# Moving the first-pair chains of a two-layer FFN kernel: own tile for the second adapter product, remainder's chain in pair 1, x requested ahead of weights, sums' low parts later

## The chip, the cores and the metric

The kernel runs on one core of a Trainium2 chip. The metric is device time in microseconds (us) of one execution. Five engines work side by side, each through its own list of instructions in order: TensorE (PE in the profile) multiplies matrices, VectorE (DVE) and ScalarE (ACT) work on 128 x 512 tiles, GpSimd (POOL) and SyncE (SP) mostly issue DMAs. They wait for each other by semaphores only.

## The reference, cut to what matters

x is 8 x 256 tokens of 1024 values. A gated FFN with adapters per batch comes first, then a linear layer with 8 experts' adapters, added to x:

```python
gate = x @ W_gate.T + 0.5 * (x @ A_gate[id].T) @ B_gate[id].T     # W_gate, W_up: 2752 x 1024, adapters of rank 16
up   = x @ W_up.T   + 0.5 * (x @ A_up[id].T)   @ B_up[id].T
act  = silu(gate) * up
down = act @ W_down.T + 0.5 * (act @ A_down[id].T) @ B_down[id].T
...                                                               # top 2 of 8 experts, softmax of their gates
out  = x + down @ base_w.T + base_b + 2 * sum_e w_e * (down @ lora_A[e].T) @ lora_B[e].T
```

## The kernel before, in words

The 2048 tokens are four chunks of 512 and go through in two supers of two chunks. In each super 21 pairs (i = 0 to 20) of 128 gate rows and 128 up rows are computed, and 64 remaining rows of each, the remainder. A pair is a 2 x 2 block product (gate and up by two chunks, input halves as the inner index), done with seven products instead of eight: A11, A12, A22 with weight blocks as they are, S1 to S4 with sums of weight blocks. Their right sides are the plain blocks B11, B12, B21, B22 of x and the sums T1 to T4. All values are fp32, split in a rounded high part and a low part (the rest); a product of two 128 x 128 blocks is three matmuls, so a product of a pair is 12 matmuls (4 inner blocks).

The lists are written out by hand. ScalarE's `hi(n)` rounds the weight slab of product n into one of six slots of `w`, VectorE's `lo(n)` computes its low part, and both run five products ahead (LEAD) of TensorE. `hi(op)`, `hi(op + 1)`, ... in pair 0 are the slabs of S3 and A22 of pair 0, then A11, A12, S2, S1, S3 of pair 1. `calc_s1` to `calc_s4` on VectorE make the weight sums from `raw`, which has four slots. The slot of a pair's up weights is free for the next pair's once `lo` of A22 is done, and the one of gate weights once `lo` of S3 is (`unit_free`, `unit_last_op`); SyncE waits for that and issues the DMA.

In pair 0 there are extra chains. Before it, `adapters` on TensorE gives x times the A matrices in two banks (t = 0 and 1, one for each chunk). ScalarE rounds that (`p_high`), VectorE takes the low part (`p_low`), both in the tile `phl`; TensorE multiplies it by `cgu` (`t_lora`, 4 matmuls); ScalarE and VectorE bring the result to `r_mv` (`r_high`, `r_low`), and `lora` adds B times `r_mv` to each product sum (semaphore `r_ready`). The remainder's own chain is: 4 `lora` matmuls on its banks, silu on ScalarE (`rem_silu_part`), times up on VectorE, high part, low part, and two matmuls with the down adapters' last tile (`adn[:, FT, t]`).

`copied` counts ScalarE's copies of a bank into X, Y and Z (the tile `ev`), of which TensorE needs one ahead of S2, one ahead of S3 and one ahead of A22, since these go on in the same bank. `gate_tail` on VectorE then gates the pair. In super 0 VectorE also computes T1 to T4 itself (`x_sums_first`), and `x_plain` and `x_sum` split them. The `id` values of the batches are read by SyncE with register loads ahead of the adapters' DMAs.

Of the kernel before, what the change touches and what calls it, by code (L numbers as in the profile page):

```python
# [136 lines left out]
def build(nc, w_stream, a_gu, a_dn, b_gu, b_dn, lora_b, to_split, kept, x_t, idx, out):  # L137
# [5 lines left out]
    with ctx:  # L143
# [23 lines left out]
        stage = sb("stage", [P, 2, 2, TOK], f32r)  # L167
        t_tmp = sb("t_tmp", [P, 4, TOK], fp32)
        t3_raw = at("t3_raw", [P, HK, TOK], fp32, stage_at)
# [23 lines left out]
        idf = sb("idf", [1, 2, BATCH], fp32)  # L193
        assert place[0] <= 229344, place
# [157 lines left out]
        def _(sp):  # L352
# [165 lines left out]
            x_plains(0, 1)  # L518
            gate_up(0, 0)
            x_plains(0, 2)  # L520
            sp.dma_start(to_split_sb[:], to_split).then_inc(const_full, 16)
            sp.dma_start(kept_sb[:], kept).then_inc(const_full, 16)
            b_group(0, 0, which[0])
            x_plains(0, 3)
# [111 lines left out]
        def _(ae):  # L636
# [61 lines left out]
            def p_high(s, t):  # L698
                ae.wait_ge(slab_used, s * OPS + O_AGU + t + 1)
                rnd(phl[:, 0], ps_p[t][:]).then_inc(p_hi, 1)  # L700
# [9 lines left out]
            def act_high(s, i, t):  # L710
                n = FT * s + i
                ae.wait_ge(gated, 3 * n + (3 if t else 1))
                if i >= 1:
                    ae.wait_ge(pdn_done, s * ENTRIES + i + 1 if i > 1 else s * ENTRIES + 2)
                else:
                    ae.wait_ge(t_ready[T3], HK * (s + 1))
# [12 lines left out]
            def rem_silu_part(t):  # L729
                dst = Y[1] if t else X[1]  # L730
                return ae.activation(dst[0:64, :], ps_rem[t][0:64, :], ACT.Silu)

            hi(0)
            hi(1)
            x_plains(0, 0)
# [3 lines left out]
            for g in (T2, T1, T4):  # L739
                x_sum(0, g, 0)  # L740
            hi(4)
            x_plains(0, 2)
            for g in (T2, T1, T4):
                x_sum(0, g, 1)
            hi(5)
            x_plains(0, 3)
            x_sum(0, T2, 2)
            x_sum(0, T2, 3)
            x_sum(0, T1, 2)
            x_sum(0, T1, 3)  # L750
# [3 lines left out]
            rnd(gw[:, :, 0:EXPERTS], eight(to_split_sb[:, C_GATE:C_GATE + KT * EXPERTS], EXPERTS)).then_inc(const_hi, 1)  # L754

            for s in range(SUPERS):
# [10 lines left out]
                hi(at0 + 7)  # L767
                hi(at0 + 8)
                if s == 0:
                    x_sum(0, T4, 2)  # L770
                    x_sum(0, T4, 3)
                for i in range(FT):
                    op = at0 + O_GU + 7 * i + LEAD
                    n = FT * s + i
                    if i == 0:
                        p_high(s, 0)
                    hi(op)
# [8 lines left out]
                    if s > 0 and i == 0:  # L786
                        ae.wait_ge(stored[0], 16 * 2 * s * RES_USES[0])
# [7 lines left out]
                    if i == 0:  # L795
                        r_high(s, 0)
                        p_high(s, 1)
# [7 lines left out]
                    if i == 0:  # L805
                        r_high(s, 1)
# [39 lines left out]
                    if i == 0:  # L846
                        for t in range(2):
                            ae.wait_ge(rem_gated, 2 * s + t + 1)
                            ae.wait_ge(r_ready, 3 * s + 2)
                            rnd(phl[0:64, t], (Y[1] if t else X[1])[0:64, :]).then_inc(rem_hi, 1)  # L850
# [61 lines left out]
                for t in range(2):  # L912
# [3 lines left out]
                    for b in range(2 * (KT + 1)):  # L916
# [7 lines left out]
                        if b == 4:  # L924
                            ae.wait_ge(gap_ready, c + 1)
                            ae.activation(wt[:, 1], wt[:, 0], ACT.Exp).then_inc(exp_done, 1)
                        if b == 8:
# [21 lines left out]
        def _(ve):  # L949
# [100 lines left out]
            def sums_odd(s, fp):  # L1050
                n = FT * s + 2 * fp + 1
                step = 4 * (PAIRS * s + fp)
                ve.wait_ge(gated, 3 * n + 3)
# [49 lines left out]
            def p_low(s, t):  # L1103
                ve.wait_ge(p_hi, 3 * s + t + 1)
                low_part(phl[:, 1], ps_p[t][:], phl[:, 0]).then_inc(p_ready, 1)
# [37 lines left out]
            ve.tensor_scalar(idc[:], idf[:, 0], 0.0, float(IDS - 1), ALU.max, ALU.min).then_inc(id_step, 1)  # L1143
            lo(0)
            lo(1)
            x_sums_first(0)
# [5 lines left out]
            for g in (T2, T1, T4):  # L1152
                x_sum(0, g, 0)
            lo(4)
            x_sums_first(2)
            x_plains(0, 2)
            for g in (T2, T1, T4):
                x_sum(0, g, 1)
            lo(5)
            calc_s1(0, 0)  # L1160
            x_sums_first(3)
            x_plains(0, 3)
            calc_s2(0, 0)
            x_sum(0, T2, 2)
            x_sum(0, T2, 3)
            calc_s4(0, 0)
            x_sum(0, T1, 2)
            x_sum(0, T1, 3)
            ve.wait_ge(const_hi, 1)
            low_part(gw[:, :, EXPERTS:], eight(to_split_sb[:, C_GATE:C_GATE + KT * EXPERTS], EXPERTS), gw[:, :, 0:EXPERTS])\  # L1170
                .then_inc(const_ready, 1)

            for s in range(SUPERS):
# [11 lines left out]
                calc_s3(s, 0)  # L1185
                if s > 0:
# [3 lines left out]
                lo(at0 + 7)  # L1190
                lo(at0 + 8)
                if s == 0:
                    x_sum(0, T4, 2)
                    x_sum(0, T4, 3)
                for i in range(FT):
# [4 lines left out]
                    if i == 0:  # L1200
                        p_low(s, 0)
# [565 lines left out]
```

## Time and profile before

| | us |
|---|---|
| median of 3 runs | 1631.59 |
| lowest, highest | 1630.62, 1634.38 |
| profiled execution, its own time | 1632.01 |
| its span, first to last instruction | 1630.2 |
| TensorE busy | 1595.7 |
| VectorE busy | 1051.6 |
| ScalarE busy | 685.7 |
| mean granted TensorE clock | 0.998 |

Times in a trace count from the start of the span. "Idle before" is the time an engine stood still just ahead of a row, with the engine, tile and line that released it behind the arrow. Where a row holds several instructions (x12), its time is from the first's start to the last's end. The durations of matmuls overlap, so the distance of starts is what counts.

### The profile page before, as it was taken

What the parts mean: (1) busy time and instruction counts of PE and PEld (TensorE: products, weight loads), DVE (VectorE), ACT (ScalarE), POOL (GpSimd) and SP (SyncE); (2) the same over time, 40 slices, a digit from 0 to 9 for tenths busy, and PEclk for the clock granted to TensorE, in tenths of its full rate; (3) what the DMA queues carried; (4) which work ended last, traced back from release to release, by engine and by line L of the source; (5) the groups of instructions that cost most, each with busy time, mean ns of one, the idle gap of its engine ahead of it and who ended that gap; (6) DMA issues with size and microseconds to landing.
All of it is one profiled execution on the core that took longest, in us unless ns stands there. A gap on an engine that the chain in (4) does not pass through costs nothing.

```text
span 1630.2 us, 19850 instructions
## 1 busy us (share of the span) xinstructions
PE 1595.7 (98%) x7004; PEld 1298.4 (80%) x7004; DVE 1051.6 (65%) x1725; ACT 685.7 (42%) x1210; POOL 144.3 (9%) x241
## 2 busy tenths in 40 slices
PE   5899999999999999999998999999999999999999
PEld 4688888888887888877886888888888788888777
DVE  8766666666668986554547666666666787555442
ACT  5534444434445454343335434444434454444321
POOL 0000000000000132001100000000000000000011
PEclk9999999999999999999999999999999999999999
DMA  5333333333357655545543333333333754335342
GB/s 195 104 104 108 101 108 103 105 110 104 111 195 245 205 188 178 174 158 179 193 144 105 109 106 105 107 110 110 111 110 110 245 181 149 109 118 168 97 162 84
DMA packets 92613, 224.39 MB, mean 138 GB/s; under 512 B 12578, under 2 KB 14754, under 8 KB 92514
## 3 DMA queue, kind: packets, MB, share of 16 engines
q1 hardware_dynamic: 74994, 165.69, 32.1%
q0 software_dynamic: 17520, 57.42, 9.6%
q8 instruction: 56, 0.92, 0.2%
q14 instruction: 43, 0.35, 0.1%
HBM read 173.78 MB, written 49.28 MB: 137 GB/s over the span
## 4 chain that ended last, share of the span: by engine, by line
PE 93%; DVE 4%; DMA 1%; issue 1%; ACT 0%; SPq 0%; DVEq 0%; ACTq 0%
PE bank L1429 93%; DVE xr L951 1%; DMA raw<-in_w_stream 1%; DVE w L951 1%; DMA x_tile<-in_x_t 0%; DVE phl L951 0%; PE bank L1662 0%; DVE r_mv L1100 0%; DVE adn L951 0%; DVE x_tile L1016 0%; DVE ev L1263 0%; DVE ev L1118 0%; DVE ev L1247 0%; DVE x_tile L1011 0%; ACT w L638 0%
## 5 line engine op out<-in xcount | busy, mean ns | idle before, releaser
L1429 PE MATMUL bank<-xr,w 128*128 128x512 f32 x6232 | 1461.5, 391 | 25.3 <-DVE xr L951 18.1
L1429 PEld LDWEIGHTS bank<-xr,w 128*128 128x128 f32 x6232 | 1172.4, 188 | 279.5 <-issue 20.3
L951 DVE TENSOR_TENSOR w<-raw,w 128x512 fp32r<-128x512 f32 (+1 forms) x266 | 180.8, 682 | 214.1 <-ACT w L638 213.8
L638 ACT ACTIVATE w<-raw 128x512 fp32r<-128x512 f32 (+1 forms) x266 | 164.3, 621 | 251.7 <-PE bank L1429 247.2
L951 DVE TENSOR_TENSOR w<-s_tmp,w 128x512 fp32r<-128x512 f32 x168 | 115.5, 688 | 192.1 <-ACT w L638 192.1
L638 ACT ACTIVATE ev<-bank 128x512 f32<-128x512 f32 x142 | 83.9, 597 | 256.7 <-PE bank L1429 256.6
L638 ACT ACTIVATE w<-s_tmp 128x512 fp32r<-128x512 f32 x168 | 104.9, 626 | 118.5 <-PE bank L1429 60.3
L951 DVE TENSOR_TENSOR xr<-x_tile,xr 128x512 fp32r<-128x512 f32 x216 | 152.0, 723 | 1.2 <-ACT xr L638 1.2
L638 ACT ACTIVATE xr<-x_tile 128x512 fp32r<-128x512 f32 x216 | 129.5, 617 | 8.6 <-DVE x_tile L1014 5.3
L951 DVE TENSOR_TENSOR w<-x_tile,w 128x512 fp32r<-128x512 f32 x100 | 73.8, 738 | 79.0 <-ACT w L638 78.0
L638 ACT ACTIVATE w<-x_tile 128x512 fp32r<-128x512 f32 x100 | 63.2, 632 | 142.8 <-PE bank L1429 142.8
L1429 PE MATMUL bank<-r_mv,b_st 128*128 128x512 f32 x208 | 69.5, 390 | 1.4 <-DVE r_mv L1100 1.4
L844 ACT ACTIVATE ev<-ev 128x512 f32<-128x512 f32 x42 | 26.5, 632 | 90.4 <-DVE ev L1263 90.4
L951 DVE TENSOR_TENSOR stage<-ev,stage 128x512 fp32r<-128x512 f32 x84 | 57.4, 685 | 0.0
L638 ACT ACTIVATE stage<-ev 128x512 fp32r<-128x512 f32 x84 | 52.7, 627 | 8.1 <-DVE ev L1118 6.1
L1238 DVE TENSOR_TENSOR ev<-ev,bank 128x512 f32<-128x512 f32 x42 | 28.9, 688 | 30.4 <-PE bank L1429 30.4
L1429 PEld LDWEIGHTS bank<-r_mv,b_st 128*128 128x128 f32 x208 | 38.9, 188 | 10.2 <-DVE r_mv L1100 2.2
L1429 PE MATMUL bank<-stage,adn 128*64 128x512 f32 x168 | 45.5, 392 | 1.1 <-DVE stage L951 1.1
L630 POOL DMA_DIRECT2D out<-ev x31 | 16.7, 541 | 303.6 <-DVE ev L1133 303.4
L573 POOL DMA_DIRECT2D op_d<-ev x20 | 11.0, 549 | 351.8 <-DVE ev L1118 304.3
L586 POOL DMA_DIRECT2D op_d<-t_tmp x60 | 32.4, 540 | 87.6 <-DVE t_tmp L1055 73.1
L1133 DVE SCALAR_TENSOR_TENSOR ev<-bank,kept_sb,ev 128x512 f32<-128x512 f32 x32 | 23.8, 748 | 23.6 <-PE bank L1429 21.7
(117 smaller groups left out, 896.7 us busy)
## 6 DMA issues: line engine op xcount, KB each, us to landing
raw<-in_w_stream SPq DMA_DIRECT2D x122, 512.0 KB, 3.8
x_tile<-op_d SPq DMA_DIRECT2D x140, 256.0 KB, 2.7
op_d<-t_tmp POOLq DMA_DIRECT2D x80, 256.0 KB, 3.0
op_d<-ev POOLq DMA_DIRECT2D x60, 256.0 KB, 2.3
x_tile<-in_w_stream SPq DMA_DIRECT2D x60, 256.0 KB, 3.9
raw<-in_w_stream SPq DMA_DIRECT2D x56, 256.0 KB, 3.7
b_raw<-in_b_gu SPq DMA_DIRECT2D x88, 128.0 KB, 2.6
x_tile<-in_x_t SPq DMA_DIRECT2D x32, 256.0 KB, 6.3
```

Source lines behind the costliest of these rows:

```text
L573: pool.dma_start(op_d[s, fp, A11], X[0]).then_inc(op_stored[A11], 16)
L586: pool.dma_start(op_d[s, fp, ph], t_tmp[:, k - 1]).then_inc(op_stored[ph], 16)
L630: pool.dma_start(out[c, m], res[m % RES]).then_inc(stored[m % RES], 16)
L638: return ae.activation(dst, src, ACT.Copy)
L844: ae.activation(Y[i % 2], Y[i % 2], ACT.Silu).then_inc(silu_done, 1)
L951: return ve.tensor_tensor(dst, src, high.bitcast(fp32), ALU.subtract)
L1133: ve.scalar_tensor_tensor(res[m % RES], ps_out[m][:], bias_sb[:, m:m + 1], res[m % RES], ALU.add, ALU.add).then_inc(out_evac, 1)
L1238: ve.tensor_tensor(y, y, ps_e[:], ALU.add).then_inc(summed, 1)
L1429: return pe.matmul(ps, left, right, start=start, stop=stop, skip_group_check=True)
```

## The change

- SyncE requests x's tiles of each quarter ahead of the weights: quarter 0 ahead of the remainder's weights, quarter 1 ahead of the register loads, and the pair's gate and up weights between quarters 2 and 3 and behind them.
- In the start of super 0 the splitting of T2, T1 and T4 is taken out from between the quarters and put behind them, T1's and T4's behind the first `r_low`.
- The second adapter product has a tile of its own, `phl2`, in the upper half of `t_tmp`. Both `p_high` stand together, `r_high(s, 0)` ahead of `hi(op)`, and `r_high(s, 1)` behind `hi(op + 4)`. On TensorE `t_lora(0)` stands ahead of S4, `t_lora(1)` behind the first `lora`, and the wait for its result is ahead of the `lora` that follows S3.
- The remainder's four `lora` matmuls stand behind S3, its silu at pair 0's end, its gating and splitting in pair 1, its two matmuls in pair 2. Its tiles are in `t_tmp` instead of X and Y.
- A silu on one column is done at the start and once in super 0's last part, so that the table is loaded there and not in pair 0.

Tiles and SyncE's first requests:

```diff
+        phl2 = at("phl2", [P, 2, TOK], f32r, t_tmp_at + 2 * TOK * 4)
+        rem_act = [t_tmp[0:64, 2 + t] for t in range(2)]
...
             sp.dma_start(ids[:], idx).then_inc(idx_full, 16)
+            x_plains(0, 0)
             unit(0, U_REM, w_stream[W_REM])
-            x_plains(0, 0)
+            x_plains(0, 1)
             sp.wait_ge(id_step, 4)
             which[0] = adapters(0)
             agu_unit(0, which[0])
-            x_plains(0, 1)
-            gate_up(0, 0)
             x_plains(0, 2)
+            unit(0, gate_unit(0), w_stream[W_GU])
+            x_plains(0, 3)
```

ScalarE in pair 0:

```diff
-                    if i == 0:
+                    if i == 0 and s > 0:
                         p_high(s, 0)
+                        p_high(s, 1)
+                        r_high(s, 0)
                     hi(op)
...
                     rnd(X[i % 2], ps_a[i % 2][:]).then_inc(copied, 1)
                     if i == 0:
-                        r_high(s, 0)
-                        p_high(s, 1)
                         x_sum(s, T3, 2)
...
                     hi(op + 2)
-                    if i == 0:
-                        r_high(s, 1)
+                    if i == 1:
+                        for t in range(2):
+                            ae.wait_ge(rem_gated, 2 * s + t + 1)
+                            rnd(phl[0:64, t], rem_act[t]).then_inc(rem_hi, 1)
...
                     hi(op + 4)
                     if i == 0:
-                        ae.wait_ge(rem_done, s + 1)
-                        if s > 0:
-                            ae.wait_ge(stored[1], 16 * 2 * s * RES_USES[1])
-                        rem_silu_part(0)
-                        rem_silu_part(1).then_inc(rem_silu, 1)
+                        r_high(s, 1)
```

VectorE ahead of pair 0:

```diff
                 lo(at0 + 7)
+                if s == 0:
+                    r_low(0, 0)
+                    for kk in range(HK):
+                        x_sum(0, T1, kk)
                 lo(at0 + 8)
+                calc_s3(s, 0)
                 if s == 0:
-                    x_sum(0, T4, 2)
-                    x_sum(0, T4, 3)
+                    for kk in range(HK):
+                        x_sum(0, T4, kk)
```

TensorE in pair 0:

```diff
                     if i == 0:
-                        product(s, i, S4, ps_c, B22, True)
                         pe.wait_ge(const_hi, 1)
                         t_lora(0)
+                        product(s, i, S4, ps_c, B22, True)
                     pe.wait_ge(copied, 3 * n + 1)
                     product(s, i, S2, a, T2, False, t_ready[T2])
                     if i == 0:
                         pe.wait_ge(r_ready, 3 * s + 1)
-                        t_lora(1)
                     pe.wait_ge(b_ready, B_STEPS * s + i + 2)
                     lora(s, i + 1, 0, 0, ps_d).then_inc(g1_done, 1)
+                    if i == 0:
+                        t_lora(1)
...
+                    if i == 0:
+                        pe.wait_ge(r_ready, 3 * s + 2)
                     lora(s, i + 1, 1, 0, ps_c).then_inc(g2_done, 1)
+                    if i == 0:
+                        for t in range(2):
+                            for which in range(2):
+                                last = lora(s, 0, t, which, ps_rem[t])
+                        last.then_inc(rem_done, 1)
```

Three places show how the lists move. First ScalarE in super 0, around the copy of A11's and A12's sum into X (`ev<-bank`, the first of the `copied` counts). `phl` and `phl_112` (`phl2`) are the adapter products, `x_tile_86` to `_97` T1 and T4, `t_raw` T3. Before:

```order
L638 ACTIVATE phl<-bank 128x512 [waits slab_used]
L638 ACTIVATE w<-s_tmp 128x512 [waits s_ready,slab_used]
L638 ACTIVATE xr<-t_raw 128x512 [waits t_calc_t3,slab_used]
L638 ACTIVATE xr<-t_raw 128x512 [waits t_calc_t3]
L638 ACTIVATE ev<-bank 128x512 [waits const_ready,slab_used]
L638 ACTIVATE r_mv<-bank 64x256 [waits zeroed,t_done]
```

And now:

```order
L643 ACTIVATE r_mv<-bank 64x256 [waits zeroed,t_done]
L643 ACTIVATE r_mv<-bank 64x256 x3
L643 ACTIVATE xr<-x_tile_86 128x512 [waits t_calc_t1]
...
L643 ACTIVATE xr<-x_tile_97 128x512 [waits t_calc_t4]
L643 ACTIVATE w<-s_tmp 128x512 [waits s_ready,slab_used]
L643 ACTIVATE xr<-t_raw 128x512 [waits t_calc_t3,slab_used]
L643 ACTIVATE xr<-t_raw 128x512 [waits t_calc_t3]
L643 ACTIVATE ev<-bank 128x512 [waits const_ready,slab_used]
```

The copy now stands behind the first `r_mv` step and behind T1's and T4's high parts. The slab rounded just ahead of T3 is S3's (`w<-s_tmp`).

Next VectorE from the low parts of pair 0's last slabs (`w<-raw` x2 are A22's and pair 1's A11) to the second `r_low` (`r_mv`, L1100 before, L1109 now). Before:

```order
L951 TENSOR_TENSOR w<-raw,w 128x512 [waits hi_done] x2
L1100 SCALAR_TENSOR_TENSOR r_mv<-r_mv,kept_sb,bank 64x256 [waits r_hi]
L1100 SCALAR_TENSOR_TENSOR r_mv<-r_mv,kept_sb,bank 64x256 x3
L976 TENSOR_TENSOR s_tmp<-raw 128x512 [waits slab_ready,raw_full3]
L1231 TENSOR_TENSOR ev<-ev,bank 128x512 [waits g1_done,copied]
```

And now:

```order
L959 TENSOR_TENSOR w<-raw,w 128x512 [waits hi_done] x2
L984 TENSOR_TENSOR s_tmp<-raw 128x512 [waits slab_ready,raw_full3]
L1249 TENSOR_TENSOR ev<-ev,bank 128x512 [waits g1_done,copied]
L990 TENSOR_TENSOR s_tmp<-s_tmp,raw 128x512 [waits s_ready,raw_full2]
L959 TENSOR_TENSOR w<-raw,w 128x512 [waits hi_done]
L1256 TENSOR_TENSOR ev<-ev,bank 128x512 [waits slab_used,copied]
L959 TENSOR_TENSOR w<-s_tmp,w 128x512 [waits hi_done]
L1109 SCALAR_TENSOR_TENSOR r_mv<-r_mv,kept_sb,bank 64x256 [waits r_hi]
```

The second `r_low` moved from ahead of `calc_s1` of pair 1, which waits for that pair's up weights (`raw_full3`), to six instructions behind it.

Last TensorE from A12 of pair 0 to the `lora` behind S2. Before:

```order
L1429 MATMUL bank<-xr,w 128x512 [waits slab_ready]
L1429 MATMUL bank<-xr,w 128x512 x11
L1429 MATMUL bank<-phl,cgu 128x512 [waits p_ready,const_hi]
L1429 MATMUL bank<-phl,cgu 128x512 x3
L1429 MATMUL bank<-xr,w 128x512 [waits t_ready_t2,slab_ready,copied]
...
L1429 MATMUL bank<-phl,cgu 128x512 [waits p_ready,r_ready]
L1429 MATMUL bank<-phl,cgu 128x512 x3
L1429 MATMUL bank<-r_mv,b_st 128x512 [waits b_ready]
```

And now:

```order
L1439 MATMUL bank<-phl,cgu 128x512 [waits p_ready,const_hi]
L1439 MATMUL bank<-phl,cgu 128x512 x3
L1439 MATMUL bank<-xr,w 128x512 [waits slab_ready]
L1439 MATMUL bank<-xr,w 128x512 x11
L1439 MATMUL bank<-xr,w 128x512 [waits t_ready_t2,slab_ready,copied]
...
L1439 MATMUL bank<-r_mv,b_st 128x512 [waits b_ready,r_ready]
L1439 MATMUL bank<-phl_112,cgu 128x512 [waits p_ready]
L1439 MATMUL bank<-phl_112,cgu 128x512 x3
```

`t_lora(0)` changed places with S4, and `t_lora(1)` with the `lora` matmul.

## Rows read from the trace of the kernel before

**Rows 1.** The page: busy times, and the chain that ended last by engine

```profile
PE 1595.7 (98%) x7004; PEld 1298.4 (80%) x7004; DVE 1051.6 (65%) x1725; ACT 685.7 (42%) x1210; POOL 144.3 (9%) x241
...
PE 93%; DVE 4%; DMA 1%; issue 1%; ACT 0%; SPq 0%; DVEq 0%; ACTq 0%
```

**Rows 2.** The chain, its longest piece: start, us, what

```profile
74.72 411.49 PE bank L1429 x1804
```

**Rows 3.** Timeline of TensorE, super 0: start, us, instructions, idle before

```profile
33.34 14.56 PE L1429 MATMUL bank<-xr,w 128*128 128x512 f32 x56 [3.14 <-DVE xr L951]
47.74 1.07 PE L1429 MATMUL bank<-phl,cgu 128*128 128x512 f32 x4
...
53.27 1.17 PE L1429 MATMUL bank<-phl,cgu 128*128 128x512 f32 x4 [1.74 <-DVE phl L951]
...
58.07 1.19 PE L1429 MATMUL bank<-r_mv,b_st 128*128 128x512 f32 x4 [0.69 <-DVE r_mv L1100]
...
63.73 3.04 PE L1429 MATMUL bank<-xr,w 128*128 128x512 f32 x12 [1.50 <-ACT ev L638]
...
74.72 4.61 PE L1429 MATMUL bank<-xr,w 128*128 128x512 f32 x12 [2.06 <-ACT ev L638]
```

**Rows 4.** Timeline of TensorE, the same places in super 1

```profile
851.14 1.07 PE L1429 MATMUL bank<-phl,cgu 128*128 128x512 f32 x4
...
867.23 3.04 PE L1429 MATMUL bank<-xr,w 128*128 128x512 f32 x12 [1.58 <-ACT ev L638]
...
878.23 3.02 PE L1429 MATMUL bank<-xr,w 128*128 128x512 f32 x12 [2.06 <-ACT ev L638]
```

**Rows 5.** Windows: length, busy PE, PEld, DVE, ACT, POOL, clock, DMA share, GB/s

```profile
10.00:20.00 10.00, 7.42 (x21) 5.44 (x22) 9.93 (x19) 7.80 (x16) 0.00 (x0) 1.00 1.03 359
...
35.00:36.00 1.00, 1.00 (x4) 0.81 (x3) 1.00 (x3) 0.00 (x0) 0.00 (x0) 0.50 0.00 0
...
76.00:77.00 1.00, 1.00 (x4) 0.81 (x3) 0.99 (x3) 0.61 (x2) 0.00 (x0) 0.50 0.80 94
...
875.00:880.00 5.00, 2.94 (x14) 2.10 (x13) 4.83 (x8) 3.30 (x6) 0.54 (x1) 1.00 0.23 88
```

**Rows 6.** Timeline of VectorE, super 0

```profile
8.38 0.69 DVE L1011 TENSOR_TENSOR x_tile<-x_tile,x_tile 128x512 f32<-128x512 f32 x1 [1.60 <-DMA x_tile<-in_x_t]
...
17.21 4.30 DVE L951 TENSOR_TENSOR xr<-x_tile,xr 128x512 fp32r<-128x512 f32 x7
...
50.44 1.96 DVE L1100 SCALAR_TENSOR_TENSOR r_mv<-r_mv,kept_sb,bank 64x256 fp32r<-64x256 f32 x4 [4.34 <-ACT r_mv L638]
...
54.24 1.29 DVE L951 TENSOR_TENSOR w<-raw,w 128x512 fp32r<-128x512 f32 x2
...
59.50 0.69 DVE L976 TENSOR_TENSOR s_tmp<-raw 128x512 f32<-128x512 f32 x1 [1.48 <-DMA raw<-in_w_stream]
```

**Rows 7.** Timeline of ScalarE: the copy into X, the first `r_high`, the table load

```profile
43.22 0.58 ACT L638 ACTIVATE ev<-bank 128x512 f32<-128x512 f32 x1
48.85 1.55 ACT L638 ACTIVATE r_mv<-bank 64x256 fp32r<-64x256 f32 x4 [5.06 <-PE bank L1429]
...
57.19 1.28 ACT L818 ACT_TABLE_LOAD   x1
60.94 0.63 ACT L818 ACTIVATE ev<-ev 128x512 f32<-128x512 f32 x1 [2.47 <-DVE ev L1231]
```

**Rows 8.** Timeline of ScalarE, super 1: eight high parts of T2 and T4

```profile
841.59 4.26 ACT L638 ACTIVATE xr<-x_tile 128x512 fp32r<-128x512 f32 x8
```

**Rows 9.** Timeline of VectorE, super 1

```profile
849.23 0.69 DVE L951 TENSOR_TENSOR phl<-bank,phl 128x512 fp32r<-128x512 f32 x1
...
853.84 1.96 DVE L1100 SCALAR_TENSOR_TENSOR r_mv<-r_mv,kept_sb,bank 64x256 fp32r<-64x256 f32 x4 [2.11 <-ACT r_mv L638]
...
857.64 1.29 DVE L951 TENSOR_TENSOR w<-raw,w 128x512 fp32r<-128x512 f32 x2
...
863.00 0.69 DVE L976 TENSOR_TENSOR s_tmp<-raw 128x512 f32<-128x512 f32 x1 [1.59 <-DMA raw<-in_w_stream]
```

More of the change, by code:

```diff
@@ L846, in _ @@
                     if i == 0:
[L847 to L850, printed above, removed]
+                        ae.wait_ge(rem_done, s + 1)
+                        rem_silu_part(0)
+                        rem_silu_part(1).then_inc(rem_silu, 1)
                 op_high(s, 0)
@@ L1219, in _ @@
                     lo(op + 2)
-                    if i == 0:
-                        r_low(s, 1)
-                    elif i % 2 == 0:
+                    if i == 1:
+                        for t in range(2):
+                            ve.wait_ge(rem_hi, 2 * s + t + 1)
+                            low_part(phl[64:P, t], rem_act[t], phl[0:64, t]).then_inc(rem_ready, 1)
+                    if i > 0 and i % 2 == 0:
                         sums_last(s, i // 2 - 1)
-                    else:
+                    elif i > 0:
                         sums_even(s, i // 2)
@@ L1243, in _ @@
                     if i == 0:
-                        for t in range(2):
-                            ve.wait_ge(rem_silu, s + 1)
-                            r = (Y[1] if t else X[1])[0:64, :]
-                            ve.tensor_tensor(r, r, ps_rem[t][64:P, :], ALU.mult).then_inc(rem_gated, 1)
+                        r_low(s, 1)
                     lo(op + 5)
@@ L1270, in _ @@
                         calc_s4(s, i + 1)
-                    if i == 0:
-                        for t in range(2):
-                            ve.wait_ge(rem_hi, 2 * s + t + 1)
-                            low_part(phl[64:P, t], (Y[1] if t else X[1])[0:64, :], phl[0:64, t]).then_inc(rem_ready, 1)
                 d0 = at0 + O_D
@@ L1501, in t_lora @@
                     pe.wait_ge(p_ready, 3 * s + t + 1)
+                    q = phl2 if t else phl
                     for which in range(2):
-                        mm(ps_t[t][which][:], cgu[:, which], phl[:, 0], start=True)
-                        last = mm(ps_t[t][which][:], cgu[:, which], phl[:, 1], stop=True)
+                        mm(ps_t[t][which][:], cgu[:, which], q[:, 0], start=True)
+                        last = mm(ps_t[t][which][:], cgu[:, which], q[:, 1], stop=True)
                     last.then_inc(t_done, 1)
@@ L1529, in _ @@
                     product(s, i, S1, ps_e, T1, True, t_ready[T1])
[L1530 to L1542 removed]
+                    if i == 1:
+                        pe.wait_ge(rem_gated, 2 * s + 2)
+                        pe.wait_ge(adn_ready, 2 * s + 2)
+                    elif i == 2:
+                        pe.wait_ge(rem_ready, 2 * s + 2)
+                        for t in range(2):
+                            last = mm(ps_pd[t][0:64, :], adn[:, FT, t], phl[:, t])
+                        last.then_inc(pdn_done, 1)
+                    if i > 0:
                         pe.wait_ge(act_ready, 2 * n)
```

108 lines of the change are left out of this document (52 added, 56 removed).

## The prediction

> **What bounds the kernel now.** I read the page first: TensorE is busy 98% of the span and holds 93% of the chain that ended last [rows 1]. The chain's longest piece runs from pair 1 of super 0 without a break, 1804 matmuls in 411.49 us, or 0.228 us each [rows 2]. The change touches none of these matmuls, so only the places count at which TensorE stands still. Its timeline shows them in the first pairs. In super 0: 1.74 us ahead of the second adapter product, 0.69 ahead of the remainder's `lora`, 1.50 ahead of A22, 2.06 ahead of S2 of pair 1 [rows 3]. Super 1 repeats the last two with 1.58 and 2.06 [rows 4]. Ahead of that lies the start: TensorE is fed by VectorE, which waits for x's first quarter until 8.38 us and then has no pause that matters until 46 [rows 6]. Last the windows for the clock: it is at 1.2 GHz in the stretch after the 3.14 us pause and again after the 2.06 us pause of super 0, but at 2.4 GHz after the equal pause of super 1 [rows 3 to 5]. Such a drop costs 1.6 us if matmuls fill it: twelve of them took 4.61 us at 74.72 and 3.02 at 878.23; with the matmuls just behind I take 1.7. Two drops are in the profile, and only the second lies on the path.
>
> The sum is made against the profiled execution's own time, 1632.01 us (span 1630.2 and 1.8 around it), which is 0.4 above the median of the runs, 1631.59.
>
> **Units.** VectorE's 128x512 operations start 0.60 us apart: seven end after 4.30, the last one's tail overlapping [rows 6]. ScalarE's start 0.53 apart, 4.26 for eight [rows 8]. `r_high` takes 1.55 and begins 1.1 after `t_lora` begins; `r_low` takes 1.96 [rows 3, 6, 7]. Weights were taken up by VectorE at 59.50, and the `lo` that freed their slot was the first of the two at 54.24, so it ended at about 54.85: 4.6 us from slot to use [rows 6].
>
> **Super 0, the start.** x's first quarter (four tiles of 256 KB) no longer has the remainder's 512 KB ahead of it, 1.4 us of transfer at 359 GB/s [rows 5], and is issued 0.4 us sooner; I take it 1.6 earlier, at 6.8 (bounds 0 and 1.9). But the two weight slabs' low parts, which VectorE did while it waited for x, now come behind the first sums: 10 operations bring it to 13.0, the four halves of the adapters' weights (1.43, as now) to 14.45, and the eight of quarter 1 to 19.4. Now that end is at 17.21 + 4 x 0.60 = 19.6 [rows 6]: nearly nothing is won so far. Then it is: with T2, T1 and T4 taken out of the quarters, VectorE is done with quarter 3 at 29.9, and TensorE's own work sets the pace, 59 matmuls from 19.4, 13.5 us, to 32.9. Before it was 33.34 + 20 x 0.228 and a clock drop, 39.6 [rows 3]. So TensorE enters pair 0 some 6.7 us sooner. The adapters' DMAs stand 1 MB of x later in SyncE's list; if they land after 13 us, all of this slips by as much.
>
> **Super 0, pair 0.** What is late next is VectorE's queue, which still has all the split sums to do. A11 and A12 end at 38.4, `t_lora(0)` at 39.3, the first `r_high` at 40.95, `r_low` at 42.95. Behind it stand 16 operations (T1 x4, the slab of S1, `calc_s3`, T4 x4, the slab of S3, T3 x4, the slab of A22): 9.65 us, to 52.6, against 54.85 now. The gain of 6.7 has shrunk to 2.3. TensorE feels it at once: S4 ends at 42.05, but the copy into X, at 43.22 now with 4.5 us to spare [rows 7], is behind S3's rounding, which waits for `calc_s3` (46.55). Rounding, two T3 parts and the copy bring it to 48.7. TensorE stands still 6.7 us there. This costs nothing in the sum, as the chain through VectorE is later still: pair 1's up weights arrive 4.6 behind 52.6, at 57.2.
>
> From there: `calc_s1`, the sum into X, `calc_s2` (1.85), ScalarE's rounding of S2's slab behind the silu (0.65), `r_high` (1.6) and `r_low` (2.0), 6.1 us, to 63.3. S3 ended at about 59.35, so TensorE waits 4.0 us for `r_ready`. One `lora` and the remainder's four take 1.2, and A22 begins at 64.5, against 63.73 now. From it to S2 of pair 1 are 38 matmuls, 8.7 us, to 73.2. The 2.06 us wait there is for the copy of A11's sum, which now stands behind the remainder's chain. With that chain moved behind, following the engines from `rem_done` (b entry, down adapters' split, last sum, silu, `calc_s4`, gating, one high part) gives a copy at 73.1. So the wait is gone, by a hair. S2 begins at 73.2 instead of 74.72: -1.5. The clock drop that followed it, 1.7, goes as well.
>
> The remainder's gating and splitting (four operations, 2.5 us) fall into pair 1. There VectorE is some 2.5 us busier, and nothing that TensorE asks for in pair 1 is nearer than 3 us by the same walk: 0. The table load, 1.28 us at 57.19, lay in ScalarE's wait until 60.94 [rows 7]: 0. The two copies of it in super 0's last part meet a ScalarE with idle time, 0 (at worst 1.3).
>
> **Super 1.** Here x is long loaded and the move gains nothing at the start. A11 began at 851.14 - 36 x 0.228 = 842.9, A12 ends at 848.4 [rows 4], and `t_lora(0)`, now ahead of S4, asks for `p_low(0)`, which ends at 849.9 as before, since only `calc_s3` changed places in front of it [rows 9]: 1.5 us of waiting. It begins at 850.0, 1.1 earlier than now, so `r_low` does too (852.7), but behind it VectorE has six operations up to A22's slab where it had four: 858.3, the time that it has now (857.64 and 0.6) [rows 9]. The weights come at 863.0 as now. Then the 6.1 us from above: `r_low` ends at 869.2, and A22 begins at 870.4 instead of 867.23 [rows 4], +3.2. The 2.06 wait goes: +1.1 at S2 of pair 1. TensorE's pauses here are 1.5, 1.2 (copy into X) and 4.9 (`r_ready`).
>
> **The clock.** The two new pauses ahead of the remainder, 4.0 and 4.9 us, are longer than either that was followed by a drop [rows 3, 5]. What follows them is worked off on the path. I take one whole drop, 1.7, in super 1 and half of one, 0.9, in super 0, where part may pass while TensorE still waits. Bounds: 0 (the pause at 876 was followed by none) and two drops in each, 6.8. The drop after the 6.7 us pause costs nothing, for the 4.0 us pause absorbs it.
>
> The Trainium skill (TensorE: Matmul & The Clock Gate, section HAM oscillation — how this bites in real kernels) says that each wait between bursts that is long enough puts the array back to half rate, so that the next burst starts cold every time. By it both supers pay a whole drop, 1633.3 instead of 1632.5; of this trace's pauses of 2 to 3 us two of three were followed by one.
>
> **Sum:** 1632.0 - 1.5 - 1.7 + 1.1 + 2.6 = 1632.5 us.
>
> **Rivals.** (1) The second adapter's result waits behind pair 1's weights, and the clock falls twice over in each super, because TensorE is at 1.2 GHz again right after the first drop: 1632.0 - 2.1 + 6.8 = 1636.7. For it: pauses of 4 to 5 us and the 1.2 GHz stretches after shorter ones. Against it: no row shows two drops in a row. It decides, as a loss that can be measured, once the drops cost 5.0 in all (1634.9 - 1629.9). (2) The clock holds at the new pauses, and x's first quarter or the adapters' weights come 1 to 2 us sooner than I take them: 1632.0 - 2.1 = 1629.9, down to 1628. For it: super 1's pause without a drop. Against it: bandwidth is full from 10 to 20 us [rows 5]. (3) The change does what its parts aim at, since the postponed sums fit in VectorE's former 4.34 us gap [rows 6] and neither copy nor `r_ready` is late: the pauses of pair 0 and 1 (6.0 and the drop's 1.7, and 6.1 in super 1) go, 1632.0 - 13.8 = 1618.2. Against it: 16 operations behind `r_low` in a queue that runs in order. (4) It doesn't do what it says: the wait for the weights behind A22's slab is the same and all else hides in it, with a drop as before: 1632.
>
> **Chances.** Forecast 0.45, rival 1 0.23, rival 2 0.17, rival 3 0.07, rival 4 0.08. A difference under 0.2% (3.3 us) can't be told from none. Against the median the bounds are 1628.3 and 1634.9. The forecast with its clock term at 0 to 5 spans 1630 to 1635, nearly all in between; rival 1 lies mostly above, rival 2 about half below, with rival 3. That gives faster 0.19, same 0.56, slower 0.25. The range, 1626.5 to 1637, leaves out rival 3 and rival 1's upper end.
>
> **What would show it.** TensorE's timeline: adapters' end at about 33 us; a pause of 6 to 7 us ahead of S2 in super 0, released by ScalarE's `ev`; a pause of 4 to 5 us released by `r_mv` in both supers between S3 and the remainder's four; no pause ahead of S2 of pair 1; in super 1 one of 1.5 us ahead of `phl`. VectorE's first x sum near 6.8, and its `calc_s1` at 57 and at 863. The prediction is wrong if the pause ahead of the remainder's four is under 2 us, if S2 of pair 1 in super 1 begins before where it does now relative to A11, or if pauses appear beyond pair 1.

## The result

The changed kernel takes 1636.26 us (median of 11 executions, 1634.15 to 1638.28), the kernel before 1631.59 (11 executions, 1629.51 to 1634.38). The ratio is 1.0029, with a 95% interval of 1.0022 to 1.0037: 4.7 us or 0.29% slower, clear of what the measurement can tell. The profiled execution took 1634.96 us, with a span of 1633.1 and a mean granted clock of 0.994; for the kernel before these are 1632.01, 1630.2 and 0.998.

The timeline of TensorE in super 0 of the changed kernel (start, us, instructions, idle before) answers to [rows 3]:

```profile
18.35 21.14 PE L1439 MATMUL bank<-xr,w 128*128 128x512 f32 x92 [1.43 <-DVE xr L959]
39.32 1.07 PE L1439 MATMUL bank<-phl,cgu 128*128 128x512 f32 x4
40.23 2.88 PE L1439 MATMUL bank<-xr,w 128*128 128x512 f32 x12
50.14 5.29 PE L1439 MATMUL bank<-xr,w 128*128 128x512 f32 x12 [7.04 <-ACT ev L643]
...
64.72 2.04 PE L1439 MATMUL bank<-r_mv,b_st 128*128 128x512 f32 x5 [2.69 <-DVE r_mv L1109]
66.55 3.94 PE L1439 MATMUL bank<-xr,w 128*128 128x512 f32 x12
70.33 0.62 PE L1439 MATMUL bank<-r_mv,b_st 128*128 128x512 f32 x2
70.78 8.32 PE L1439 MATMUL bank<-xr,w 128*128 128x512 f32 x36
```

And in super 1, which answers to [rows 4]:

```profile
849.79 1.17 PE L1439 MATMUL bank<-phl,cgu 128*128 128x512 f32 x4 [1.47 <-DVE phl L959]
...
854.92 3.01 PE L1439 MATMUL bank<-xr,w 128*128 128x512 f32 x12 [1.21 <-ACT ev L643]
...
868.91 2.50 PE L1439 MATMUL bank<-r_mv,b_st 128*128 128x512 f32 x5 [4.40 <-DVE r_mv L1109]
871.20 4.34 PE L1439 MATMUL bank<-xr,w 128*128 128x512 f32 x12
...
875.83 8.32 PE L1439 MATMUL bank<-xr,w 128*128 128x512 f32 x36
```

The reader is to see three things. The first products run without a break from 18.35, and the first adapter product starts at 39.32, 8.4 us sooner than before (2.7 of them because it now stands ahead of S4's twelve matmuls). Then TensorE stands still 7.0 us for ScalarE's copy into X. And the five `lora` matmuls with `r_mv` wait 2.7 and 4.4 us for VectorE. The 36 matmuls in one row (A11, A12 and S2 of pair 1) show that the pause of 2.06 us ahead of S2 is gone in both supers. S2 of pair 1 starts 24 matmuls into that row, at 76.2 and 881.3; before it was 74.72 and 878.23.

The windows (length, busy PE, PEld, DVE, ACT, POOL, clock, DMA share, GB/s) show the price behind the pauses, as [rows 5] did for before:

```profile
64.00:66.00 2.00, 1.28 (x4) 1.09 (x5) 1.95 (x4) 0.00 (x0) 0.00 (x0) 0.83 0.00 0
66.00:68.00 2.00, 2.00 (x6) 1.54 (x6) 0.48 (x1) 1.15 (x3) 0.00 (x0) 0.50 0.00 0
...
866.00:868.00 2.00, 0.00 (x0) 0.00 (x0) 1.58 (x4) 1.95 (x5) 0.00 (x0) 0.86 0.01 4
...
870.00:872.00 2.00, 2.00 (x6) 1.58 (x5) 0.18 (x1) 0.50 (x1) 0.00 (x0) 0.50 0.03 8
872.00:874.00 2.00, 2.00 (x6) 1.55 (x5) 1.81 (x4) 1.68 (x5) 0.00 (x0) 0.50 0.00 0
```

A clock of 0.50 is 1.2 GHz. There a window of 2 us touches six matmuls, where the same window of experiment 2, at a clock of 1.00, touches eleven. By the share in the first window of each, the clock fell at 65.3 in super 0, just after the five `lora` matmuls had begun, and at 867.4 in super 1, still in the pause. In super 1 the stretch is about twice as long as the one at 76 us before: A22 takes 4.34 us, and the five `lora` matmuls ahead of it 2.50 instead of 1.3.

VectorE's timeline in super 0 answers to [rows 6]:

```profile
6.88 0.69 DVE L1019 TENSOR_TENSOR x_tile<-x_tile,x_tile 128x512 f32<-128x512 f32 x1 [3.75 <-DMA x_tile<-in_x_t]
...
13.63 1.43 DVE L959 TENSOR_TENSOR w<-raw,w 128x256 fp32r<-128x256 f32 x4 [0.52 <-ACT w L643]
...
53.04 0.68 DVE L959 TENSOR_TENSOR w<-raw,w 128x512 fp32r<-128x512 f32 x1
...
58.49 0.69 DVE L984 TENSOR_TENSOR s_tmp<-raw 128x512 f32<-128x512 f32 x1 [2.73 <-DMA raw<-in_w_stream]
...
62.70 1.96 DVE L1109 SCALAR_TENSOR_TENSOR r_mv<-r_mv,kept_sb,bank 64x256 fp32r<-64x256 f32 x4 [0.40 <-ACT r_mv L643]
```

A22's slab is done at 53.7, pair 1's weights are taken up at 58.49 and the second `r_low` starts six operations later, at 62.70. TensorE has waited for it since 62.0.

### The profile page after: what moved, and what is told of

Its sections match the earlier page's. It is cut to its first block, busy times and chain, and to the rows that moved or that the text cites. A ratio compares the mean times of both kernels' runs of the same rounds, so it can differ in the third digit from the quotient of the medians.

```text
span 1633.1 us, 19845 instructions
## 1 busy us (share of the span) xinstructions
PE 1597.4 (98%) x7004; PEld 1301.2 (80%) x7004; DVE 1052.2 (64%) x1725; ACT 685.2 (42%) x1211; POOL 143.7 (9%) x241
## 4 chain that ended last, share of the span: by engine, by line
PE 94%; DVE 3%; issue 1%; DMA 1%; ACT 1%; SPq 0%; ACTq 0%; DVEq 0%
PE bank L1439 94%; DVE xr L959 1%; DMA raw<-in_w_stream 1%; DVE r_mv L1109 0%; DVE w L959 0%; ACT r_mv L643 0%; PE bank L1675 0%; SPq L403 0%; DMA raw<-in_a_gu 0%; ACT w L643 0%; DVE stage L959 0%; SPq L358 0%; PE bank L1681 0%; DVE ev L1133 0%; DVE ev L1249 0%
```

## The experiments

All are timed in five rounds beside the kernel before, whose median was 1631.3 to 1631.7 in each of them.

**1. The second `r_high` and `r_low` back ahead of the weights.**

On ScalarE in pair 0 of the changed kernel:

```diff
                     hi(op + 3)
+                    if i == 0:
+                        r_high(s, 1)
...
                     hi(op + 4)
-                    if i == 0:
-                        r_high(s, 1)
```

And on VectorE:

```diff
                     lo(op + 2)
+                    if i == 0:
+                        r_low(s, 1)
...
                     lo(op + 4)
...
-                    if i == 0:
-                        r_low(s, 1)
```

> The changed kernel with only the second r_high and r_low moved ahead of what waits for pair 1's up weights: r_high(s, 1) behind hi(op + 3), ahead of the wait for the first sum, and r_low(s, 1) ahead of calc_s1. Theory A (the pause at r_ready and the clock drops behind it are the whole loss): the pauses of 2.7 and 4.4 us ahead of the remainder's four matmuls go, A22 then waits for the copy into Z for about 1 us, S2 of pair 1 begins near 72 instead of 76.2 us and in super 1 some 6 us sooner; 8 to 10 us less, about 1627. Rival B (the wait for pair 1's weights only moves to the next consumer, A22's copy): under 2 us less, 1634 to 1636.

Measured: 1626.94 us (1626.66 to 1629.41), ratio to before 0.9972 (0.996 to 0.9983). That is 9.3 less than the changed kernel. TensorE's timeline, super 0 and super 1:

```profile
18.52 22.70 PE L1439 MATMUL bank<-xr,w 128*128 128x512 f32 x92 [1.81 <-DVE xr L959]
41.06 1.07 PE L1439 MATMUL bank<-phl,cgu 128*128 128x512 f32 x4
...
51.88 5.33 PE L1439 MATMUL bank<-xr,w 128*128 128x512 f32 x12 [7.04 <-ACT ev L643]
...
65.39 3.01 PE L1439 MATMUL bank<-xr,w 128*128 128x512 f32 x12 [0.45 <-ACT ev L643]
...
865.78 3.03 PE L1439 MATMUL bank<-xr,w 128*128 128x512 f32 x12 [1.71 <-ACT ev L643]
```

The pause at `r_ready` is gone, and A22 waits 0.45 and 1.71 us for the copy into Z. The 7.04 us ahead of S2 of super 0 stay. Theory A holds, the rival falls.

One thing differs for another reason. The first adapter product starts at 41.06 here and at 39.32 in the changed kernel, although the lists are the same up to there: the 92 matmuls ahead take 22.70 us instead of 21.14. Between 20 and 22 us the granted clock is 0.50 in this trace and 1.00 in the changed kernel's, so this is a clock drop that comes in some executions only. The first adapter product is 1.7 us later by it, and it may be why this execution took 1628.71, 1.8 above the median. Four executions took 1626.7 to 1626.9 and three 1628.2 to 1629.4.

**2. Matmuls into an unused bank in the pause.**

```diff
                     if i == 0:
+                        pe.wait_ge(summed, 3 * n + 1)
+                        for _ in range(8 if s == 0 else 14):
+                            mm(ps_d[:], cgu[:, 0], phl[:, 0], start=True, stop=True)
                         pe.wait_ge(r_ready, 3 * s + 2)
```

> The changed kernel with 8 (super 0) and 14 (super 1) matmuls into an unused bank in the pause ahead of r_ready, 1.8 and 3.2 us of work that delays nothing; no chain is altered. Theory A (clock): TensorE is busy in the pauses, the 1.2 GHz stretches behind them are gone or halved, 3 to 5 us less, 1631 to 1633. Rival (the drops come whatever fills the pause, or cost nothing on the path): within 1 us of the changed kernel, 1636.

Measured: 1631.91 us (1630.25 to 1634.12), 4.35 less than the changed kernel, with 22 matmuls more. TensorE's timeline in super 1, and a window behind it:

```profile
847.64 1.16 PE L1439 MATMUL bank<-phl,cgu 128*128 128x512 f32 x4 [1.48 <-DVE phl L959]
...
862.23 3.33 PE L1439 MATMUL bank<-phl,cgu 128*128 128x512 f32 x14
866.62 1.42 PE L1439 MATMUL bank<-r_mv,b_st 128*128 128x512 f32 x5 [1.06 <-DVE r_mv L1109]
867.88 2.91 PE L1439 MATMUL bank<-xr,w 128*128 128x512 f32 x12
```

```profile
870.00:872.00 2.00, 2.00 (x11) 1.65 (x10) 1.97 (x5) 0.32 (x1) 0.00 (x0) 1.00 0.30 53
```

Counted from the first adapter product (847.64 here, 849.79 in the changed kernel), the wait for `r_mv` ends where it ended, but behind it the five matmuls take 1.42 instead of 2.50 us and A22 2.91 instead of 4.34, at a clock of 1.00. So the clock drops behind the two pauses are worth 4.35 us in the medians (4.7 between the profiled executions), nearly the whole difference to before; no chain was touched. Theory A holds.

**3. Super 1's first adapter product behind S4 as before.** For s > 0, `t_lora(0)` stands behind S4, `r_high(s, 0)` behind the copy into X and `r_low(s, 0)` behind the first two T3 parts.

```diff
+                    if i == 0 and s > 0:
+                        product(s, i, S4, ps_c, B22, True)
                     if i == 0:
                         pe.wait_ge(const_hi, 1)
                         t_lora(0)
+                    if i == 0 and s == 0:
                         product(s, i, S4, ps_c, B22, True)
```

> The changed kernel with super 1's first adapter product as before: t_lora(0) behind S4, first r_high behind the copy into X, first r_low behind the first two T3 parts; super 0 is as changed. Theory A (the pauses of 1.5 and 1.2 us in super 1 hide in the wait for r_ready, since A22's slab is ready only 0.6 us sooner): 0 to 0.7 us less. Rival (they lie on the path): 2.7 us less, 1633.6.

Measured: 1634.82 us (1633.41 to 1636.38), 1.4 less than the changed kernel, between the two. TensorE's timeline in super 1:

```profile
857.50 0.50 PE L1441 MATMUL bank<-r_mv,b_st 128*128 128x512 f32 x1 [0.92 <-DVE r_mv L1110]
...
869.95 2.50 PE L1441 MATMUL bank<-r_mv,b_st 128*128 128x512 f32 x5 [5.58 <-DVE r_mv L1110]
```

The time is 0.7 more than theory A's upper end and 1.2 short of the rival. The pauses of 1.47 and 1.21 us give way to one of 0.92, and the wait at `r_ready` grows from 4.40 to 5.58: most of what was saved is waited for again. A little more than A22's earlier slab (0.6) was gained; the medians, with ranges that overlap, don't settle the rest.

**4. The start alone**, on the kernel before: the order of requests, and the splitting of T2, T1 and T4 behind the quarters, with T1's and T4's around `lo(at0 + 8)`.

> The kernel before with only the start changed: x requested ahead of weights and the sums' low parts behind the quarters. Pair 0's chains stay as before. Theory A (TensorE enters pair 0 some 6 us sooner, but VectorE's queue gives back all but about 1.7 us at A22's slab): 1.5 to 2 us less than before, 1629.5 to 1630; with a pause of 4 us ahead of the first adapter product. Rival (the earlier entry is worth what it shows, with the clock drop at 34 us gone): 6 us less, 1625.5.

Measured: 1628.64 us (1627.55 to 1631.51), 2.9 less than before, ratio 0.9982 (0.9973 to 0.9991). TensorE's timeline in super 0, and VectorE's row at pair 1's weights:

```profile
18.59 23.84 PE L1424 MATMUL bank<-xr,w 128*128 128x512 f32 x104 [1.70 <-DVE xr L949]
45.30 1.15 PE L1424 MATMUL bank<-phl,cgu 128*128 128x512 f32 x4 [2.87 <-DVE phl L949]
...
72.09 3.03 PE L1424 MATMUL bank<-xr,w 128*128 128x512 f32 x12 [2.09 <-ACT ev L639]
```

```profile
56.86 0.69 DVE L974 TENSOR_TENSOR s_tmp<-raw 128x512 f32<-128x512 f32 x1 [1.21 <-DMA raw<-in_w_stream]
```

Against 59.50 this is 2.6 sooner, and S2 of pair 1 starts 2.6 sooner as well; the expected 1.7 was 0.9 short. The pause of 2.09 us ahead of it is the one of before, but no clock drop follows it here (3.03 us for the twelve matmuls, 4.61 before), so that the profiled executions lie 4.4 apart and the medians 2.9. The pause ahead of the first adapter product is there, 2.9 instead of 4 us. The rival's 6 us are not: VectorE's queue gives them back.

**5. Experiments 1 and 3 together, with T4 split behind A22's slab in super 0.**

On VectorE (ScalarE has the same behind `hi(op + 1)`, and both lose it ahead of pair 0):

```diff
                         x_sum(s, T3, 3)
                         lo(op + 1)
+                        if s == 0:
+                            for kk in range(HK):
+                                x_sum(0, T4, kk)
```

> The changed kernel with three moves: the second r_high and r_low ahead of what waits for pair 1's weights, super 1's first adapter product behind S4 as before, and in super 0 T4's splitting on ScalarE and VectorE behind A22's slab. Theory A (super 0's pair 0 is set by VectorE's queue up to A22's slab, four operations or 2.4 us shorter here; super 1 has the A22 slab 0.6 us sooner): pair 1's weights are taken up 2.4 us sooner in super 0, and the time is 2.5 to 3.5 us below that of the first move alone (1626.9), 1623.5 to 1624.5. Rival (the copy into Z or T4's parts bind instead): under 1 us below, 1626.

Measured: 1626.07 us (1624.49 to 1626.45), 0.9 below experiment 1. The median is the rival's, and in the trace theory A's part in super 0 is missing. TensorE's timeline, super 0 and 1, then VectorE's at the second `r_low` and ScalarE's at S3's slab:

```profile
51.83 5.33 PE L1441 MATMUL bank<-xr,w 128*128 128x512 f32 x12 [7.03 <-ACT ev L643]
...
65.34 3.02 PE L1441 MATMUL bank<-xr,w 128*128 128x512 f32 x12 [0.46 <-ACT ev L643]
...
863.41 3.03 PE L1441 MATMUL bank<-xr,w 128*128 128x512 f32 x12 [1.47 <-ACT ev L643]
```

```profile
59.92 1.97 DVE L1110 SCALAR_TENSOR_TENSOR r_mv<-r_mv,kept_sb,bank 64x256 fp32r<-64x256 f32 x4 [2.69 <-ACT r_mv L643]
61.92 0.69 DVE L985 TENSOR_TENSOR s_tmp<-raw 128x512 f32<-128x512 f32 x1
```

```profile
49.48 0.63 ACT L643 ACTIVATE w<-s_tmp 128x512 fp32r<-128x512 f32 x1 [3.09 <-DVE s_tmp L996]
```

Super 1 is 2.4 us better (A22 at 863.41 instead of 865.78), super 0 not at all (65.34 and 65.39). With the late `r_low` gone, the pauses that experiment 3 had seen hidden (1.47 and 1.21 us against 0.92) lie on the path. That the medians are only 0.9 apart comes from how the executions fall. Here two took 1624.5 to 1624.6 and three 1626.1 to 1626.5, a gap as in experiment 1, but the median lies in the other group; both profiled executions have the clock drop at 20 us. Group against group it is 2.2 to 2.5 us less. In super 0 pair 1's weights no longer set the pace, since their row has no wait: it stands behind `r_low`, which waits for S2 and `t_lora(1)`, and these for the copy into X. That copy is behind S3's slab, which waits for `calc_s3` (L996): 1.0 us with T4's high parts ahead of it on ScalarE, 3.09 without them. `calc_s3` itself stands on VectorE behind the first `r_low` and T1's low parts, and ahead of T4's.

**6. The same with 14 matmuls into an unused bank in the pause ahead of S2 of super 0.**

```diff
+                    if i == 0 and s == 0:
+                        pe.wait_ge(r_ready, 3 * s + 1)
+                        for _ in range(14):
+                            mm(ps_e[:], cgu[:, 0], phl[:, 0], start=True, stop=True)
                     pe.wait_ge(copied, 3 * n + 1)
```

> The same with 14 matmuls into an unused bank in super 0's pause ahead of S2, behind the wait for the first r_ready; 3.2 us of work in a pause of about 4.6. Theory A (the 1.2 GHz stretch over S2 of super 0 is now on the path, since nothing waits long behind it): 1 to 2.5 us less than without. Rival (the stretch is covered by later waits): within 0.5 us of it.

Measured: 1624.46 us (1624.15 to 1625.86). The median is 1.6 below experiment 5's (1624.49 to 1626.45), but the ranges overlap. TensorE's timeline in super 0:

```profile
45.81 3.51 PE L1441 MATMUL bank<-phl,cgu 128*128 128x512 f32 x14 [0.92 <-DVE r_mv L1110]
...
51.92 4.61 PE L1441 MATMUL bank<-xr,w 128*128 128x512 f32 x12 [2.61 <-ACT ev L643]
...
64.73 3.06 PE L1441 MATMUL bank<-xr,w 128*128 128x512 f32 x12 [0.46 <-ACT ev L643]
```

With that pause cut from 7.03 to 0.92 and 2.61 us, S2 takes 4.61 instead of 5.33, and A22 starts 0.6 sooner (65.34 there). Again the executions form two groups, three at 1624.2 to 1624.5 and two at 1625.8 to 1625.9, and the median has changed groups; group against group the gain is 0.2 to 0.5 us. So theory A's 1 to 2.5 us aren't shown. What the prediction could call free, as a longer wait stood behind it, is on the path once that wait is gone, but only with the 0.6 us that the trace shows, as the clock drop was shortened and not taken away.

**7. The remainder's move alone**, on the kernel before: four `lora` behind S3, silu at pair 0's end, gating and splitting in pair 1, product in pair 2, tiles in `t_tmp`.

> The kernel before with only the remainder's chain moved (four matmuls behind S3, silu at pair 0's end, gating and splitting in pair 1, its product in pair 2, tiles in t_tmp); adapter products, start and table load as before. Theory A (this part alone takes away the 2.06 us pause ahead of S2 of pair 1 in both supers and about 1 us of the pause ahead of A22): 5 to 6 us less than before, 1626. Rival (it only trades the pause for one ahead of A22, as in the changed kernel): within 1 us of before, 1631.

Measured: 1624.65 us (1622.61 to 1625.48), 6.8 less than before, ratio 0.9953 (0.9939 to 0.9966). TensorE's timeline, super 0 and super 1:

```profile
62.89 3.02 PE L1425 MATMUL bank<-xr,w 128*128 128x512 f32 x12 [1.54 <-ACT ev L639]
72.01 3.01 PE L1425 MATMUL bank<-xr,w 128*128 128x512 f32 x12 [0.20 <-ACT ev L639]
...
861.84 3.02 PE L1425 MATMUL bank<-xr,w 128*128 128x512 f32 x12 [1.53 <-ACT ev L639]
870.95 3.02 PE L1425 MATMUL bank<-xr,w 128*128 128x512 f32 x12 [0.20 <-ACT ev L639]
```

This is 0.8 us more than theory A's upper end. The pause of 2.06 shrinks to 0.20 in both supers, and S2 behind it takes 3.01 in super 0 instead of the 4.61 that it took before at the lower clock. The pause of 0.7 ahead of the remainder's `lora` is gone too. The one ahead of A22 keeps its length, but A22 comes 0.8 sooner after the same wait for weights (59.62 here, 59.50 before). Theory A holds, except that its second microsecond was found in that place and not ahead of A22.

**8. Start and remainder together.**

> The kernel before with the remainder's move and the changed start, but t_lora, p_high and r_high where they were. Theory A (the two parts add, and the adapter products' new places are all that the change loses by): 1631.5 - 2.9 - 5.5 = 1623. Rival (they share a wait): 1626, the sum of neither.

Measured: 1622.40 us (1621.89 to 1623.20), 9.0 less than before, ratio 0.9944 (0.993 to 0.9957). They add but for 0.7.

**9 to 12. On this kernel one part each, and then all.** (9) First the second adapter product's tile, with `p_high(1)` and `p_low(1)` beside the first ones:

```diff
                     if i == 0:
                         p_high(s, 0)
+                        p_high(s, 1)
                     hi(op)
...
                         r_high(s, 0)
-                        p_high(s, 1)
```

> The start and the remainder's move on the kernel before (1622.4), and the second adapter product's own tile alone: p_high(1) and p_low(1) stand beside the first ones, nothing else of the adapter chains moves. Theory A (the 1.7 us pause ahead of t_lora(1) shrinks to the wait for r_ready, about 1 us, and A22's slab of pair 0 comes 0.6 us sooner in each super): 1 to 1.5 us less, 1621. Rival (p_low(1) ahead of the slab of S3 and T3's parts delays what TensorE or SyncE waits for): 0 to 1 us more.

Measured: 1621.14 us (1620.56 to 1622.12), 1.3 less, though the ranges overlap a little. TensorE's timeline in super 0:

```profile
49.90 1.19 PE L1423 MATMUL bank<-phl,cgu 128*128 128x512 f32 x4 [0.91 <-DVE r_mv L1098]
```

The pause ahead of `t_lora(1)` is 0.91 us, now a wait for `r_mv`, where it was 1.73 for `phl` in kernel 8. Theory A holds.

(10) Then the second `r_high` and `r_low` where the changed kernel has them. This is experiment 1 in reverse, except that `r_high` comes from behind `hi(op + 2)`, its place before, and not `hi(op + 3)`:

> The start and the remainder's move on the kernel before (1622.4), with the second r_high and r_low at the changed kernel's places, behind what waits for pair 1's weights; all else as there. Theory A (this move alone is the loss): a pause of about 4 us at r_ready in both supers, A22 some 4 us later, and clock drops behind it: 1622.4 + 8 and 3 to 5 for the drops, 1633 to 1636. Rival (it hurts only together with the moves of t_lora): 1 to 3 us more, 1625.

Measured: 1633.40 us (1632.59 to 1635.14), 11.0 more than without, and slower than before (ratio 1.0014, 1.0005 to 1.0023) in spite of the two parts that gain 9.0. TensorE's timeline, super 0 and super 1:

```profile
63.01 2.50 PE L1420 MATMUL bank<-r_mv,b_st 128*128 128x512 f32 x5 [5.34 <-DVE r_mv L1096]
...
867.53 2.50 PE L1420 MATMUL bank<-r_mv,b_st 128*128 128x512 f32 x5 [5.70 <-DVE r_mv L1096]
```

Both rows show the five matmuls at the low clock, 2.50 us. Theory A holds in that this one move, at two places in the lists and without the moves of `t_lora`, is enough for the loss: 11.0 us here, 9.3 in the changed kernel (experiment 1).

(11) The silu table loaded early:

> The start and the remainder's move on the kernel before (1622.4), with the silu table loaded at the start and in super 0's last part. Theory A (the load of 1.28 us hides in ScalarE's wait for the first sum): within 0.5 us of 1622.4. Rival (the load lies on the path to the silu): 1 to 2.5 us less.

Measured: 1621.85 us (1621.38 to 1622.92) against 1622.40 (1621.89 to 1623.20). The ranges overlap and the ratios to before are the same, 0.9944: no gain that can be told.

(12) And the tile and the table together:

> All parts that helped, on the kernel before: the start, the remainder's move, the own tile for the second adapter product with both splits side by side, and the early silu table; t_lora, r_high and r_low stay where they were. Theory A (the parts add): 1620.5 to 1621. Rival (table and tile share ScalarE's idle time, so that one of them gives nothing): 1621.1 or more.

Measured: 1621.07 us (1620.74 to 1621.89), ratio to before 0.9939 (0.9925 to 0.9952). The table adds nothing to the tile (1621.14); the time lies between what theory A and the rival gave. This kernel beats the one before by 10.6 us and the changed one by 15.2.

## Why the prediction was right or wrong, point by point

- **The sum.** 1632.5 was forecast and 1636.26 measured. That is inside the range, but the likeliest outcome, no change that can be told (0.56), didn't come; slower had 0.25. The median is close to rival 1's 1636.7, but its mechanism is there only in part. It wanted two whole drops behind the pause in each super, 6.8 us in all. The trace shows 1.7 and 2.6, and experiment 2 puts them at 4.35, less than the 5.0 from which rival 1 was to decide. Part of the rest is the lateness in super 0 below, which rival 1 didn't have, so its nearness is partly luck.
- **The step that failed is the clock term**, taken as 0.9 for super 0 and 1.7 for super 1. The trace of after puts it at 1.7 and 2.6. In super 0 the five matmuls and A22 took 0.7 and 1.0 longer than at 2.4 GHz, so the whole drop fell on work; in super 1 they took 1.1 and 1.5 longer. Experiment 2 measures the term in the medians as 4.35, against 2.6 in the sum. The rule of the Trainium skill (TensorE: Matmul & The Clock Gate, section HAM oscillation — how this bites in real kernels), that a burst behind a long enough wait starts cold each time, is borne out in super 1, where the clock fell at 867.4 and the burst began at 868.91. In super 0 the burst began at 64.72 at a clock of 1.00, which fell at 65.3. Of the one drop each that I worked out beside the rule, super 0 paid 1.7 as said and super 1 2.6. My reason for half a drop in super 0, that part may pass while TensorE still waits, held for none of it in the profiled execution.
- **A second step was off**, in the sum's -1.5: VectorE's chain in super 0 came 1.4 us later than worked out, the clock aside (the two points on super 0 below). The profiled execution is 2.5 above the sum. Of these the clock terms make 1.7 (0.8 and 0.9) and that chain 1.4; the shorter wait at `r_ready` of super 1 takes back some 0.5.
- **One execution against the median.** The profiled execution of after, 1634.96, is 1.3 below its median, that of before 0.4 above. The mean granted clock goes with the spread: 0.995 in the execution of 1634.15 us, 0.991 in that of 1638.28. Where the others lost the clock is not on record. One place is likely, the stretch at 20 us, where experiment 1's trace has a drop and this one has none. A term of this kind has to be worked out for several executions.
- **The start** was right in its mechanism: VectorE's first sum at 6.88 (6.8 forecast), and little gained until quarter 1. The adapters' weights made VectorE wait 0.52 us (13.63 instead of 13.0), as ScalarE, which rounds them first, had waited for their DMA until 12.88. This is the condition that the prediction named, and TensorE's pair 0 began 0.9 late by the forecast: `t_lora(0)` at 39.32 instead of 38.4.
- **Pair 0 of super 0** carried that slip on: A22's slab 53.7 (52.6), weights 58.5 (57.2), second `r_low` done at 64.7 (63.3), A22 at 66.55 (64.5), of which 0.7 is the clock. The pause for the copy into X was 7.04 (6.7), that at `r_ready` 2.69 (4.0; S2 at the low clock had shortened it from the other side). That the drop behind the first pause costs nothing while the second stands behind it is argued from this, not tested. Once the second is gone, shortening the drop brings A22 0.6 us forward (experiment 6).
- **Super 1** came out as worked out: pauses 1.47, 1.21 and 4.40 (1.5, 1.2, 4.9); weights at 862.7 (863.0), A22 at 871.2 (870.4, plus the slow matmuls).
- **The gain at S2 of pair 1** was right: no pause there in either super. The work moved into pair 1 cost nothing to be seen. The table load was worth nothing (experiment 11).
- **Rival 3**, that the parts do what they aim at, came true in part: the start and the remainder gain alone, but the start 2.9 us and not the 6 that TensorE's earlier entry shows, and the last kernel gains 10.6, not 13.8. In the second adapter product's chain its own tile gains 1.3, but the later `r_high` and `r_low` lose 11.0. The prediction had priced the remainder's move only inside the whole change, where the later `r_low` hides it; alone it is worth 6.8 us.

What stays open: the difference of 5.9 us between the medians of experiment 1 and the last kernel. In the profiled executions it is 7.6. By the starts of S2 of pair 1 (74.50 and 874.89 there, 69.07 and 867.27 here), 5.4 us of it arise up to pair 1 of super 0 and 2.2 in super 1. 1.7 of the 5.4 is experiment 1's clock drop at 20 us, which all its later steps inherit. The last kernel has a drop at the same place (25.44 us for 104 matmuls, 23.85 in kernel 9), but its pause ahead of the first adapter product takes it up (1.28 instead of 2.86). Super 1's part goes with `t_lora(0)` behind S4 (experiment 5). The 3.7 left in super 0 were not tried alone. The trace points to the 7.0 us wait for the copy into X, which hangs on `calc_s3` behind the first `r_low` and T1's low parts; in the last kernel `calc_s3` stands ahead of both.

## What to carry to other kernels

A step that TensorE waits for must not stand in an engine's list behind one that waits for a DMA, even if it frees a stretch that looked crowded: one such move cost 11.0 us and outweighed two parts that were worth 9. Price a new pause with the time at the lower clock behind it (here 1.7 us behind pauses of 2.5 to 2.7, 2.0 to 3.0 behind pauses of 4.4 to 5.7), and compare that with the pauses it replaces. When a change has several parts, time each alone; the time of the changed kernel told nothing of what they were worth. And before comparing medians of a few executions that are 1 or 2 us apart, see whether the executions fall into groups with and without a clock drop.

## What the runs showed of the hardware

A pause of TensorE can cost more than half its length again. Behind 4.40 us (super 1 of the changed kernel) matmuls ran at 1.2 GHz for 5.3 us, which cost 2.6: from the first of the five to the end of A22's twelve there are 6.5 us, where 17 starts of 0.228 are 3.9. Filling 3.3 us of that pause with matmuls into an unused bank kept the granted clock at 1.00, although 1.06 us of pause stayed. Shorter pauses are followed by a drop only at times. Pauses of 2.06 to 2.09 us ahead of S2 of pair 1 were in super 0 of the kernel before, and were not in its super 1 and in experiment 4. In the kernel with the own tile, a pause of 1.93 us (super 1, ahead of A22) was, and pauses of 1.46 and 1.53 at the same place in kernels 8 and 12 were not:

```profile
858.06 4.21 PE L1423 MATMUL bank<-xr,w 128*128 128x512 f32 x12 [1.93 <-ACT ev L642]
```
